# Scores of two attention layers: rows in groups of four heads on 64 partitions, first-layer tiles in adjacent pairs

### What does this kernel compute?

```python
# first layer, per batch
scores = einsum('bhsd,bhnd->bhsn', Q, K) / SCALE          # 16 heads x 100 rows x 361 keys
topk_scores, topk_indices = top_k(scores, 32)
context = einsum('bhsk,bhskd->bhsd', softmax(topk_scores), sel_V)
x = x + context @ Wo.T + bo
x = x + moe(layernorm(x))                                  # 8 experts, 2 per token, and a shared one
# second layer: rotary positions on Q and K, softmax over all keys
x = x + attention(layernorm(x)) @ W_o.T
x = x + ffn_fp6(layernorm(x))
```

### Which lines change?

The rows are put in another order. Four heads (64 partitions) make a group of 400 rows: three full tiles of 128 rows, and 16 rows left over; the rest rows of the four groups make the last tile of 64 rows. A full tile's scores are now one product over 64 partitions, at partition 0 or 64; the last tile's are two products over 128. In the first layer the two tiles of a pair come from groups on different halves of the partitions and are scored one right after the other, at the third tick; their exponentials are taken together at the second tick, into four buffers instead of two. The second layer's tiles are still scored one by one. GpSimd writes 400 columns per half of the features instead of 800, and 64 columns of rest rows. A full tile completes one head, and the last tile four.

```diff
@@ constants @@
-HALF0 = HPC * TOK
-SEAM = HALF0 // P
-H0_COLS = (SEAM + 1) * P
-H1_PAD = HALF0 - SEAM * P
-H1_COLS = ROWS - SEAM * P
+HPG = 4
+NGR = NH // HPG
+GP = HPG * HD
+GROWS = HPG * TOK
+PIECES = GROWS // P
+REST = GROWS - PIECES * P
+HALF = 2 * PIECES
@@ buffers @@
-        QB0 = [sb(f"QB0_{h}", [P, (H0_COLS, H1_COLS)[h]]) for h in (0, 1)]
-        QB1 = [sb(f"QB1_{h}", [P, (H0_COLS, H1_COLS)[h]]) for h in (0, 1)]
+        QB0, QB1 = sb("QB0", [P, KC, GROWS]), sb("QB1", [P, KC, GROWS])
+        QL0, QL1 = sb("QL0", [P, KC, NGR * REST]), sb("QL1", [P, KC, NGR * REST])
...
-        E = [sb(f"E{n}", [P, KEYS]) for n in range(2)]
+        E = [sb(f"E{n}", [P, KEYS]) for n in range(4)]
@@ order of rows @@
+        def place_of(t):
+
+            return 2 * (t // HALF) + t % 2, t % HALF // 2
+
         def heads_of(t):
 
-            done = lambda u: min(NH, (ROWS if u == NT - 1 else (u + 1) * P) // TOK)
-            return range(done(t - 1) if t else 0, done(t))
+            if t == NT - 1:
+                return [HPG * g + PIECES for g in range(NGR)]
+            g, piece = place_of(t)
+            return [HPG * g + piece]
...
+        def ebuf(b, t):
+
+            return (b.par + t // 2) % 2 * 2 + t % 2
@@ TensorE @@
-            def scores(ps, QB, K, t):
-                n = rows_of(t)
-                if t < SEAM:
-                    parts = [0]
-                elif t == SEAM:
-                    parts = [0, 1]
-                else:
-                    parts = [1]
-                for h in parts:
-                    r0 = t * P - (SEAM * P if h else 0)
-                    last = mm(ps[0:n, 0:KEYS], QB[h][:, r0:r0 + n], K[:, h, :], start=(h == parts[0]), stop=(h == parts[-1]))
-                return last
-
-            def scores0(b, t):
-                if t in (0, SEAM):
-                    pe.wait_ge(qb0_ready, b.n(KC, 2 if t else 1))
-                wait(pe, e0_ready, b.n(NT, t - 1))
-                wait(pe, s0_read, b.n(NT, t - 1))
-                scores(S0[alt(b, t)], QB0, K0[b.par], t).then_inc(s0_full, 1)
+            def scores(ps, QB, QL, K, t):
+                if t == NT - 1:
+                    n = rows_of(t)
+                    for c in range(KC):
+                        last = mm(ps[0:n, 0:KEYS], QL[:, c, :], K[:, c, :], start=(c == 0), stop=(c == KC - 1))
+                    return last
+                g, piece = place_of(t)
+                c, p0 = g // 2, g % 2 * GP
+                return mm(ps[0:P, 0:KEYS], QB[p0:p0 + GP, c, piece * P:(piece + 1) * P], K[p0:p0 + GP, c, :])
+
+            def scores0(b, tiles):
+                for t in tiles:
+                    if t in (0, HALF):
+                        pe.wait_ge(qb0_ready, b.n(KC, 2 if t else 1))
+                    wait(pe, e0_ready, b.n(NT, t - 1))
+                    wait(pe, s0_read, b.n(NT, t - 1))
+                for t in tiles:
+                    scores(S0[alt(b, t)], QB0, QL0, K0[b.par], t).then_inc(s0_full, 1)
...
-                    if k % 4 in (2, 3):
-                        t = 2 * (k // 4 + 1) + k % 4 - 2
+                    if k % 4 == 2:
                         if k // 4 == NG - 1:
-                            t -= 2 * NG
                             if prep:
                                 A.wait_read(pe, st, "k0b")
-                                scores0(prep, t)
-                        elif att0 and t < NT:
-                            scores0(att0, t)
+                                scores0(prep, (0, 1))
+                        elif att0:
+                            t = 2 * (k // 4 + 1)
+                            scores0(att0, range(t, min(t + 2, NT)))
@@ ScalarE @@
-                wait(act, w0_ready, b.n(NT, t - 1))
-                nc.scalar.activation(E[q][0:n, :], S0[q][0:n, 0:KEYS], ACT.Exp, bias=nb0_of(t)).then_inc(e0_ready, 1)
+                wait(act, w0_ready, b.n(NT, t - 2 if t < 3 else t - 3))
+                nc.scalar.activation(E[ebuf(b, t)][0:n, :], S0[q][0:n, 0:KEYS], ACT.Exp, bias=nb0_of(t)).then_inc(e0_ready, 1)
...
-                    if k % 4 in (1, 2) and att0 and 2 * (k // 4) + k % 4 - 1 < NT:
-                        exp_all(att0, 2 * (k // 4) + k % 4 - 1)
+                    if k % 4 == 1 and att0:
+                        for t in range(k // 4 * 2, min(k // 4 * 2 + 2, NT)):
+                            exp_all(att0, t)
@@ GpSimd @@
-            def by_head(QB, h, q, ready):
-
-                c0 = H1_PAD if h else 0
-                nc.gpsimd.tensor_tensor(QB[h][:, c0:c0 + HPC * TOK].rearrange("p (h n) -> p h n", h=HPC), q.unsqueeze(1).to_broadcast([P, HPC, TOK]),
-                                        headmask[:, :].unsqueeze(2).to_broadcast([P, HPC, TOK]), ALU.mult).then_inc(ready, 1)
+            def by_head(QB, c, q):
+
+                return nc.gpsimd.tensor_tensor(QB[:, c, :].rearrange("p (h n) -> p h n", h=HPG), q.unsqueeze(1).to_broadcast([P, HPG, TOK]),
+                                               headmask[:, 0:HPG].unsqueeze(2).to_broadcast([P, HPG, TOK]), ALU.mult)
+
+            def rest_rows(QL, c, q):
+
+                m0 = HPG + c * NGR
+                return nc.gpsimd.tensor_tensor(QL[:, c, :].rearrange("p (g r) -> p g r", g=NGR),
+                                               q[:, TOK - REST:TOK].unsqueeze(1).to_broadcast([P, NGR, REST]),
+                                               headmask[:, m0:m0 + NGR].unsqueeze(2).to_broadcast([P, NGR, REST]), ALU.mult)
```

More of the change, by code:

```diff
@@ L133, in attention_ffn_kernel @@
         ident16 = sb("ident16", [P, P], BF16)
-        headmask = sb("headmask_sb", [P, HPC])
+        headmask = sb("headmask_sb", [P, HPG + KC * NGR])
         rope_c, rope_s = sb("rope_c_sb", [P, KEYS]), sb("rope_s_sb", [P, KEYS])
@@ L541, in scores1 @@
                         pe.wait_ge(e0_ready, NT * BATCH)
-                scores(s1_bank(st, t), QB1, K1, t).then_inc(s1_full, 1)
+                scores(s1_bank(st, t), QB1, QL1, K1, t).then_inc(s1_full, 1)
             def expert_up(st, u):
@@ L749, in read_weights @@
                 n = rows_of(t)
-                read(T, st, use, [(PT[:, :, t * P:t * P + n], TB[:, 0:KPAD].rearrange("p (c n) -> p c n", c=NKC)[:, :, 0:n], None)])
+                src = TB[:, 0:KPAD].rearrange("p (c n) -> p c n", c=NKC)[:, :, 0:n]
+                if t == NT - 1:
+                    dst = PT[:, :, :].rearrange("p c (g r) -> p c g r", g=NGR)[:, :, :, PIECES * P:GROWS]
+                    src = src.rearrange("p c (g r) -> p c g r", g=NGR)
+                else:
+                    g, piece = place_of(t)
+                    dst = PT[:, :, g * GROWS + piece * P:g * GROWS + (piece + 1) * P]
+                read(T, st, use, [(dst, src, None)])
             def exp_rest(b, t):
@@ L1180, in difference @@
                     T.wait_full(gp, use_step, ("pt0", t - 2))
-                nc.gpsimd.tensor_tensor(WT[q][0:n, 0:KEYS], E[q][0:n, :], ER[q][0:n, :], ALU.subtract).then_inc(w0_ready, 1)
+                nc.gpsimd.tensor_tensor(WT[q][0:n, 0:KEYS], E[ebuf(b, t)][0:n, :], ER[q][0:n, :], ALU.subtract).then_inc(w0_ready, 1)
             def step(st):
@@ L1221, in step @@
                             for h in range(KC):
-                                by_head(QB1, h, QR[:, 0, h, :], qb1_ready)
+                                rest_rows(QL1, h, QR[:, 0, h, :])
+                                by_head(QB1, h, QR[:, 0, h, :]).then_inc(qb1_ready, 1)
                                 nc.gpsimd.tensor_tensor(K1[:, h, :], KP[:, h, :], KS[:, h, :], ALU.add).then_inc(k1_ready, 1)
@@ L1261, in step @@
                             if att0:
-                                gp.wait_ge(s0_full, att0.n(NT, (SEAM + 1, NT)[h]))
-                            by_head(QB0, h, QT[:, h, :], qb0_ready)
+                                gp.wait_ge(s0_full, att0.n(NT, (HALF, NT)[h]))
+                            if h:
+                                for c in range(KC):
+                                    rest_rows(QL0, c, QT[:, c, :])
+                            by_head(QB0, h, QT[:, h, :]).then_inc(qb0_ready, 1)
                         if k == 15:
@@ L1286, in _ @@
             for q in (0, 1):
-                QB = (QB0, QB1)[q]
-                ms += [(QB[0][:, HALF0:H0_COLS], 0.0), (QB[1][:, 0:H1_PAD], 0.0),
-                       (WT[q][:, KEYS:KPAD], 0.0), (E1[q][:, KEYS:KPAD], 0.0), (V0[q][:, :, :, HD], 1.0), (V1[q][:, :, :, HD], 1.0)]
+                ms += [(WT[q][:, KEYS:KPAD], 0.0), (E1[q][:, KEYS:KPAD], 0.0), (V0[q][:, :, :, HD], 1.0), (V1[q][:, :, :, HD], 1.0)]
             for dst, value in ms:
@@ L1307, in _rope_tables, with _masks @@
     return np.ascontiguousarray(c), np.ascontiguousarray(s.astype(np.float32))
+def _masks():
+    import numpy as np
+    p = np.arange(P)
+    own = p[:, None] // HD % HPG == np.arange(HPG)[None]
+    last = p[:, None] // HD % HPG == PIECES
+    rest = [last & (np.arange(NGR)[None] == 2 * c + p[:, None] // GP) for c in range(KC)]
```

(3 more changed lines are left out.)

### What did one profiled run look like?

One profiled execution on the slowest core, in us unless ns is written; L12 is line 12 of the kernel. 1 busy time (PEld: TensorE's weight loads), 2 busy tenths in 40 slices (PEclk: granted clock), 3 DMA queues, 4 the chain that ended last, 5 costly groups with the idle time before them and its releaser, 6 DMA issues.

```text
span 1281.8 us, 28239 instructions
## 1 busy us (share of the span) xinstructions
PE 1168.0 (91%) x8260; PEld 924.2 (72%) x8260; DVE 1046.4 (82%) x3247; ACT 745.2 (58%) x1658; POOL 681.4 (53%) x1032
## 2 busy tenths in 40 slices
PE   4688999999999999899999999999998999999985
PEld 2466677787867778677777878677786777777663
DVE  3979898989879897788979898797977889897333
ACT  2545566675746666465655757466574656666542
POOL 2634545465645656465653655456464655655542
PEclk9677899999989999899999999899998999999997
DMA  6400000001000000000000010000001000000000
GB/s 191 148 13 27 16 28 16 16 16 31 13 21 28 19 20 15 30 13 23 24 22 15 17 31 13 21 28 19 16 16 33 13 19 28 8 24 9 13 7 7
DMA packets 25873, 34.21 MB, mean 27 GB/s; under 512 B 3394, under 2 KB 23146, under 8 KB 25706
## 3 DMA queue, kind: packets, MB, share of 16 engines
q1 hardware_dynamic: 25706, 32.18, 8.0%
HBM read 22.97 MB, written 1.64 MB: 19 GB/s over the span
## 4 chain that ended last, share of the span: by engine, by line
PE 64%; DVE 18%; issue 9%; ACT 4%; POOL 3%; DVEq 0%; DMA 0%; SPq 0%; ACTq 0%; another core or an unknown queue 0%; POOLq 0%
PE C L432 12%; PE PB L432 12%; PE PA L432 11%; PE S L432 9%; PE TB L469 8%; DVE R L1116 6%; DVE V L1095 5%; PE S0a L432 4%; PE S0b L432 4%; DVE nb L1025 2%; ACT ER L757 1%; ACT XE L820 1%; PE PA L484 1%; DVE gsc L1053 1%; DVE XN L927 1%
## 5 line engine op out<-in xcount | busy, mean ns | idle before, releaser
L432 PEld LDWEIGHTS C<-V,PT 128*100 128x100 f32 (+1 forms) x3072 | 325.2, 171 | 44.5 <-ACT PT L735 20.4
L432 PE MATMUL C<-V,PT 128*100 128x17 f32 (+1 forms) x3072 | 320.2, 236 | 11.5 <-ACT PT L735 11.2
L1116 DVE MATCH_REPLACE8 R<-V,R 128x361 f32<-128x361 f32 (+1 forms) x624 | 319.4, 519 | 0.0
L1095 DVE MAX8 V<-R 128x8 f32<-128x361 f32 (+1 forms) x624 | 302.3, 521 | 5.1 <-DVE R L1116 3.0
L735 ACT ACTIVATE PT<-TB 128x384 f32<-128x384 f32 (+1 forms) x416 | 198.9, 478 | 175.7 <-PE TB L469 175.6
L1181 POOL TENSOR_TENSOR WT<-E,ER 128x361 f32<-128x361 f32 (+1 forms) x208 | 198.3, 955 | 142.4 <-ACT ER L757 140.9
L1193 POOL TENSOR_SCALAR nb<-V 128x1 f32<-128x1 f32 (+1 forms) x208 | 38.6, 190 | 309.4 <-DVE V L1095 294.8
L432 PE MATMUL S<-K,QB 128*128 128x361 f32 (+1 forms) x424 | 177.8, 510 | 2.6 <-POOL QB L1167 2.3
L1025 DVE TENSOR_REDUCE nb<-S 128x1 f32<-128x361 f32 (+1 forms) x196 | 102.3, 522 | 91.2 <-PE S L432 91.2
L891 ACT ACTIVATE E<-S,nb 128x361 f32<-128x361 f32 (+1 forms) x196 | 110.6, 564 | 76.7 <-DVE nb L1025 75.6
L757 ACT ACTIVATE ER<-R,nb 128x361 f32<-128x361 f32 (+1 forms) x208 | 122.9, 593 | 15.5 <-issue 14.1
(11 more groups left out here) (159 smaller groups left out, 2072.5 us busy)
## 6 DMA issues: line engine op xcount, KB each, us to landing
ctxT<-in_ctxT SPq DMA_DIRECT2D x32, 361.0 KB, 3.1
KS<-KP SPq DMA_DIRECT2D x32, 180.5 KB, 2.1
PT<-in_w_up SPq DMA_DIRECT2D x4, 704.0 KB, 5.1
PT<-in_w_down SPq DMA_DIRECT2D x8, 256.0 KB, 3.5
Xin<-in_x SPq DMA_DIRECT2D x16, 100.0 KB
QR<-QR SPq DMA_DIRECT2D x32, 50.0 KB, 1.8
out<-X SPq DMA_DIRECT2D x16, 100.0 KB
PT<-in_w_down SPq DMA_DIRECT2D x8, 96.0 KB, 3.8
```

Of the source, the lines that this page charges most:

```text
L432: return nc.tensor.matmul(o, l, r, start=start, stop=stop)
L1095: ins = nc.vector.max(out=V8[0:n, q, r, :], in_=src)
L1116: ins = nc.vector.match_replace(out=r_of(t)[0:n, :], in_to_replace=V8[0:n, q, r, :], in_values=src, imm_value=GONE)
```

### What were the times without the change?

| | before |
|---|---|
| time, median of 3 runs | 1284.05 us (1278.49 to 1286.26) |
| span of the profiled execution | 1281.8 us |
| mean granted TensorE clock | 0.937 |
| TensorE matmul busy | 1168.0 us, 91% |
| TensorE weight load busy (overlaps) | 924.2 us, 72% |
| VectorE busy | 1046.4 us, 82% |
| ScalarE busy | 745.2 us, 58% |
| GpSimd busy | 681.4 us, 53% |
| chain that ended last | TensorE 64%, VectorE 18%, issue 9%, ScalarE 4%, GpSimd 3% |

### What happened to the run time?

Slower: a run takes 16.1% more time than it did.

The changed kernel takes 1505.87 us (1485.18 to 1516.94, 4 runs) against 1285.15 us (1278.49 to 1290.65): a ratio of 1.161, interval 1.156 to 1.167. By the medians it is 221 us slower. The ratio compares the fast runs alone (1485.18 and 1497.19 us), and the profiled execution is one of the two slower ones.

What follows compares the result with a forecast made beforehand. TensorE was taken to bound the kernel; 29 us of pair overlap against 30 to 66 us of shape changes left 0 to 37 us more, about two thirds reaching the end: 1296 us, between 1250 and 1322.

Steps and rivals of the forecast that it cites:

- the change of the array's shape: Score products on TensorE: 288 visits to the half-size shape cost 66 us, or about 30 us if narrow rows cost half.
- 1.4 us later at each batch border, mostly covered: Batch border: the last tile ends four heads instead of one, 1.4 us later, a small term mostly covered.
- TensorE bounds the kernel: Where the change acts, TensorE is busy 91% of the span and holds 64% of the chain of waits.
- about two thirds of what TensorE gains in busy time reach the end: Of the net 0 to 37 us more on TensorE, about two thirds reach the kernel's end.
- The number of score products does not fall: Per layer and batch: fourteen score products before, twelve and two afterwards, so all gain lies in overlap.
- The gain of a pair: First layer's 96 adjacent pairs: overlap saves 0.30 us a pair, 29 us in all; complete overlap would give 58 us.
- the way to 1255 us: Strongest rival: shape change free for narrow rows, pairs overlap, some 29 us leave TensorE; faster by over 1% had chance 0.33.
- between 0 and 37 us more on TensorE: Net on TensorE of the pairs' overlap against the visits' change of shape: between 0 and 37 us more.
- The second tile of a pair, scored a tick earlier: First layer: earlier scoring can take back part of VectorE's 21.4 us of waits for scores, a small term.

### Why was the prediction wrong?

The forecast was 1296 us, within 1250 to 1322; the kernel takes 1505.87. Slower was given the largest chance, and the direction came true, but 12 us more were forecast and 221 were measured. The reason given for the direction, the change of the array's shape, accounts for some 20 us of them. The forecast was a sum of durations at full clock and had no term for the clock itself.

**The main cause.** TensorE's mean granted clock fell from 0.937 to 0.799. The time given away by it, estimated as (1 - clock) x span, rose from 81 to 304 us, which is 223 of the 231 us between the two profiled spans. TensorE was busy 215 us longer, VectorE and ScalarE kept their busy times, and GpSimd lost 25 us. The half-height products account for nearly half of the loss: with every full tile back on 128 partitions and all else of the change kept, the kernel took 1408.27 us (clock 0.864), so they cost 98 us; without the burst at the last tile, they cost 94 us (1438.78 against 1344.57 us, clock 0.849 against 0.928). Both layers' products have a part in it. With the second layer's lone products alone half height the kernel took 1493.45 us at a clock of 0.844; of its 85 us more than the 1408.27 about half is the clock, and the rest the longer duration of these products. With the first layer's pairs alone half height it took 1396.35 us at 0.862, no loss. With both half height the clock fell to 0.799, so the pairs cost clock beside lone half-height products, and what they save in duration went into that. Products over 72 partitions, which did not overlap and had no longer duration, gave 1472.6 us (clock 0.820), so the clock falls without the overlap and without the change of shape. Why the chip grants a lower clock for products over fewer partitions is not shown by these runs.

**The second cause** was a term that the forecast called "1.4 us later at each batch border, mostly covered". The last tile ends four heads instead of one, 24 short products in a row, and at their end the trace shows the clock fall to half, once for 24 us in which TensorE has no gap. With three of the four heads multiplied with V at earlier tiles, the kernel on 128 partitions went from 1408.27 to 1344.57 us, with the clock from 0.864 to 0.928. In the kernel before, the same burst alone cost less, 1317.05 against 1287.32 us, a ratio of 1.025, partly by the clock and partly by waits.

**What remains**, 50 us: with products over 128 partitions, the heads spread and the first layer's tiles one by one, the new order still took 1336.99 us. What is left of the change there is the last tile's second product, the places of the heads, the four exponential buffers and GpSimd's extra writes of the rest rows; that was not taken apart, and the cause of these 50 us stays open. With the pairs back to back, where 57 us were left, some 15 of them were the clock and 33 idle time of TensorE. Scoring the two tiles of a pair back to back was worth 8 us of loss by the medians, within the spread of the runs.

The steps of the forecast, one by one:

- TensorE bounds the kernel: right, and the reason why the clock counts in full. Its share of the chain of waits rose from 64 to 73%. That about two thirds of what TensorE gains in busy time reach the end was too low: it was busy 215 us longer, and the span grew by 231.
- The number of score products does not fall: right, TensorE ran 8260 matmul instructions in both.
- The gain of a pair was put at 0.30 us if products start in order, 0.61 at most. The step was undersized. Both halves run together in both passes, and the pair takes 0.81 us instead of 1.22, about 0.41 us less. The Trainium skill (TensorE: Matmul & The Clock Gate, Part 3: Packing small matmuls) says that matmuls in different row groups run concurrently, with starts about 4 ns apart. The trace agrees that they run at once; the starts lie 6 or 7 ns apart in nearly all pairs.
- The change of shape was put at 0.23 us a visit, taken from half-width products, or half of that. The full price was near: a lone half-height product costs 0.27 us, 0.08 ahead of it and 0.19 in it, and a pair pays the 0.08 as well. The Trainium skill (TensorEngine Tiling (Array Packing), Key Properties) says that changing the tiling mode drains the engine; the trace agrees so far as it shows this time at each visit. So the way to 1255 us, by free changes of shape, was closed.
- At full clock these two terms come, by an estimate from these durations, to 192 x 0.27 = 52 us more and 96 x 0.33 = 32 us less. "between 0 and 37 us more on TensorE" held for what it summed, and this was not where the 221 us were.
- The second tile of a pair, scored a tick earlier, was to take back part of VectorE's waits for scores: it did. The waits of its search for first-layer scores fell from 34.4 to 16.3 us, with no gain to the kernel, which waits for TensorE.
- The rival that should have stood beside these is on the slow side: that the same number of products, made smaller, loses the full clock.

The step that failed is the one left unspoken: that durations read at full clock stay valid after the change, which put the clock's term at nothing. The page before gave 0.937, with the clock at 90% or more of full in 31 of 40 slices, and the forecast took that as given; the runs showed 0.799 in its place, some 223 us. The burst at the last tile, put at 1.4 us a border and mostly covered, failed for the same reason: it was worth 64 us in the new order.

### What carries over to other kernels?

On a kernel that TensorE bounds, add a term for the clock: a score product over 128 partitions that held TensorE 0.61 us at 2.4 GHz held it 1.20 us at 1.2 GHz, and here that outweighed every duration in the sum. Be wary of changes that keep the count of instructions and make each use less of the array (64 partitions instead of 128, long runs of products with few columns). Overlapping pairs do not make up for it by themselves: alone they gained 12 us by the medians of an estimated 32, and beside lone half-height products they gained nothing (1505.87 us with them, 1493.45 us with the pairs over 128 partitions). After such a change look at the granted clock first; here a busy share of 91% before and after hid a loss of 16%.

### What did the runs show of the hardware that was not expected?

- The granted clock fell with TensorE's row showing no gap: in the changed kernel it went from 1.00 to 0.50 between 662 and 663 us and stayed there until about 686 us, with 4.00 of every 4 us busy. The Trainium skill (TensorE: Matmul & The Clock Gate, Part 1: The HAM clock gate) describes the low clock as the state after an idle stretch; here the burst of 17-column products went before it, and a busy row did not prevent it.
- Zeros are not free to remove. A product over 128 partitions, where the added 64 hold only zeros in the tile's queries, took the same two passes, and the kernel with such products kept the clock at 0.864 where the half-height one had 0.799.
- Two half-height products in different halves of the array interleave pass by pass: in the changed kernel's trace the first passes start at 636.03 us both, the second passes at 636.44 us both.
- The same product on 72 partitions does not overlap with its neighbour (631.10, then 632.45 us); on 64 it does.
- A lone product over 64 partitions costs more than one over 128: at full clock it held TensorE 0.80 us against 0.61.
